# One language model layer on one core: work at the end of a pass placed outside the flag branch, between two passes

## The chip, the cores and the metric

One core of a Trainium2 chip. The metric is the device time of one execution in microseconds (us). The engines are TensorE (PE, with its weight loads as PEld), VectorE (DVE), ScalarE (ACT), GpSimd (POOL) and SyncE (SP, which here issues DMAs). Each has its own instruction queue, and they wait for one another through semaphores.

## The reference

Eight sequences of 1024 tokens, width 512. Cut to what matters:

```python
h = W_adapted[x]                                    # rows of an embedding table, 64 of them adapted
n = layernorm(h)
B_ssm, C_ssm, delta_bias = split(n @ Wx)            # 128, 128 and 32 columns
delta = softplus(delta_bias[..., :, None] + B_ssm[..., None, :])
hst = exp(delta_t * A) * hst + delta_t * delta_t    # scan over 1024 steps, 32 heads x 128 states
y = einsum('blhn,bln->blh', hs, C_ssm)
h = h + ((y + n * Dp) * sigmoid(n @ Wg + bg)) @ Wo
n2 = layernorm(h)
logits = n2 @ Wr + br                               # the router: 128 of 1024 tokens of each sequence
weights, idx = top_k(logits, 128)
h[idx] += softmax(weights) * (gelu(n2[idx] @ W1 + b1) @ W2 + b2)
```

## The kernel before

The kernel is a software pipeline over the 8 batches (sequences). The function `passes` runs the body `one` for pass -1 to pass 9. Pass b does four things side by side, each for another batch: `pre` (embedding rows, layernorm, projections and gate of batch b + 1), `ssm` (the 32 scans of batch b), `post` (output projection, second layernorm and router logits of batch b - 1) and `ffn` (router and feed-forward of batch b - 2). Passes 3 to 6 are a hardware loop (`Fori`, line 236); the others are written out. All engines go through the same 32 steps h of a pass, one head per step, and the order on each engine's queue is the order of the code.

One head h goes through four engines. PE adds the head's column of `db_parts` to `ps_z` (`next_z`, line 655; for head 0 after a fresh start from `br_raw`, line 648). ScalarE takes Exp of `ps_z` into `u` (line 518), squares the u of the head before (`square`, line 481), takes Ln (line 527) and the decay of the head before (`decay`, line 487). VectorE scans the head two steps back (`scan`, line 937). PE contracts four heads at a time into `ps_y` (line 668), and VectorE picks the diagonal from it (`pick`, lines 952 and 957). So after step 31 of a pass, square and decay of head 31 and scans of heads 30 and 31 are left over.

`db_parts` holds the head values of a batch, split in a high part (line 473, a ScalarE copy of `db_raw`) and a low part (line 943, a VectorE subtraction). PE can begin head 0 of the new batch when both are there.

The softplus has two forms. VectorE sets a flag at step 31 (`careful_i`, line 1059), and the helper `either` lets ScalarE and VectorE each wait for it, load it into a register (line 223) and branch (line 224): the body for large values with `careful=True`, or the plain one. Every pass with `ssm` (0 to 7) begins so on these two engines. The other three engines run without a branch. With the inputs here the plain body runs.

In the kernel before, the leftovers stand inside the branch bodies. ScalarE's body begins with the high part and ends with `square(31)` and `decay(31)`. VectorE's body begins with `scan(b - 1, 30)`, the low part, `scan(b - 1, 31)`; then the steps follow. In step 0 with `ffn`, the router of batch b - 2 places its logits on a diagonal (`one_hot`, line 875), which PE broadcasts (line 741), ScalarE copies to `logit_row` (line 495, ahead of the Exp of the same step) and VectorE ranks (lines 881 to 897, steps 2 to 4).

POOL and SP enter a pass by themselves: POOL gathers the embedding rows of the next batch (line 376), lays the adapted rows over them (line 384), and VectorE takes their statistics (line 999).

Of the kernel before, what the change touches and what calls it, by code (L numbers as in the profile page):

```python
# [71 lines left out]
def build(nc, ids, W, delta_t, train_row, train_col, Wx, Wg, bg, Wo, A_t, Dp, Wr, br, W1, b1_t, W2, b2, out):  # L72
# [7 lines left out]
    with ctx:  # L80
# [134 lines left out]
        def either(eng, one):  # L215

            def run(b, ssm=False, **parts):
                if not ssm:
                    one(b, **parts)
                    return  # L220
# [5 lines left out]
                with eng.Else():  # L226
                    one(b, ssm=True, **parts)
            return run
# [235 lines left out]
        def _(act):  # L464
            act.preload_act_table_set(NATURAL_LOG_EXP)
            act.wait_ge(s_split, 1)

            def one(b, pre=False, ssm=False, before=False, post=False, ffn=False, careful=False):
                if ssm:

                    wait(act, s_pe, TILES * (b + 1))
                    wait(act, s_z, 2 * H * b)
                    act.activation(db_parts[:, :], db_raw[:, :], ACT.Copy).then_inc(s_dbh, 1)

                def square(h):

                    i = H * b + h
                    wait(act, s_d, i + 1)
                    if h % GROUP == 0:
                        wait(act, s_y, 2 * (GROUPS * b + h // GROUP - 1))  # L480
                    act.activation(x[:, h // GROUP % 2, h % GROUP, :], u[:, h % USLOTS, :], ACT.Square).then_inc(s_xa, 1)  # L481

                def decay(h):
                    i = H * b + h
                    wait(act, s_d, i + 1)
                    wait(act, s_scan, H * b + a_free(h))
                    act.activation(a[:, h % ASLOTS, :], u[:, h % USLOTS, :], ACT.Exp, scale=a_t[:, h:h + 1]).then_inc(s_a, 1)  # L487

                for h in range(H):
# [10 lines left out]
                    if ssm:  # L500
# [18 lines left out]
                        if h and not on_pool(h - 1):  # L519
                            square(h - 1)  # L520
# [8 lines left out]
                    if ssm:  # L529
                        if h:  # L530
                            decay(h - 1)
# [80 lines left out]
                if ssm:  # L612
                    if not on_pool(H - 1):
                        square(H - 1)
                    decay(H - 1)
# [4 lines left out]
            passes(act, either(act, one))  # L620
# [164 lines left out]
        def _(dve):  # L785
# [77 lines left out]
            def router(b, step, count):  # L863
# [9 lines left out]
                if step == 0:  # L873
                    dve.wait_ge(s_lg, TILES * (b + 1))
                    dve.tensor_tensor(one_hot[:, :, :], ident[:, :].unsqueeze(1).broadcast_to([P, TILES, P]),
                                      logit[:, :].unsqueeze(2).broadcast_to([P, TILES, P]), ALU.mult).then_inc(s_dg, 1)
                    for q in (0, 3):
                        chain(dve.memset(rank[:, q, :], 0.0))
# [49 lines left out]
            def one(b, pre=False, ssm=False, before=False, post=False, ffn=False, careful=False):  # L928
                def scan(c, h):
                    i = H * c + h  # L930
                    s = x[:, h // GROUP % 2, h % GROUP, :]
                    wait(dve, s_a, i + 1)
                    if on_pool(h):
                        wait(dve, s_xp, POOL_HEADS * c + pool_heads(h))
                    else:
                        wait(dve, s_xa, (H - POOL_HEADS) * c + h + 1 - pool_heads(h))
                    dve.tensor_tensor_scan(s, a[:, h % ASLOTS, :], s, 0.0, ALU.mult, ALU.add).then_inc(s_scan, 1)  # L937

                if before:
                    scan(b - 1, H - 2)  # L940
                if ssm:
                    wait(dve, s_dbh, b + 1)
                    dve.tensor_tensor(db_parts[H:2 * H, :], db_raw[H:2 * H, :], db_parts[H:2 * H, :].bitcast(F32), ALU.subtract)\
                       .then_inc(s_dbl, 1)

# [15 lines left out]
                if before:  # L961
                    scan(b - 1, H - 1)
# [108 lines left out]
            passes(dve, either(dve, one))  # L1071
# [34 lines left out]
```

## Time and profile before

| | |
|---|---|
| median of 3 runs | 1930.39 us (1928.75 to 1944.18) |
| the profiled execution | 1926.18 us |
| its span, first to last instruction | 1924.4 us |
| busy: PE, DVE, ACT, POOL | 1388.8, 1439.9, 1358.1, 605.6 us |
| 256 scans (line 937) | 624.5 us busy, 2440 ns each |
| chain that ended last | PE 46%, issue 17%, DVE 16%, ACT 16% |

A row of the timeline gives the start, the length, the engine, the line, the operation, what is written and read, the shapes, and in brackets how long the engine stood idle before it and what ended that. "issue" means that the engine waited for nothing that the profile shows. A name with q (DVEq, ACTq) is the engine's sequencer, which handles waits, registers and branches itself and puts the rest in the engine's queue. In the chain of waits each row is a start, a length and what filled it.

### The profile page before, as it was taken

Reading aid. Unit: us, or ns where it says so; the run is one execution under the profiler, and the core shown is the slowest. Engines: PE = TensorE matmul, PEld = TensorE weight load, DVE = VectorE, ACT = ScalarE, POOL = GpSimd, SP = SyncE. Lnnn points to the kernel's source line nnn. Section 1 sums busy time; section 2 is a strip of 40 time slices with the busy share of each in tenths; the row PEclk is TensorE's granted clock in tenths of the full one; section 3 lists DMA queues with packets and bytes.
Section 4 is the critical chain, followed back from the end, with each engine's and each line's share of the span. In section 5 each row is a group of like instructions: output and inputs, shape, how many; then the busy total and the mean of one; then the engine's idle time right before and its main releaser. Section 6 shows DMA issues by size and latency. Waiting matters only on the chain.

```text
span 1924.4 us, 27926 instructions
## 1 busy us (share of the span) xinstructions
PE 1388.8 (72%) x9218; PEld 959.5 (50%) x9218; DVE 1439.9 (75%) x1950; ACT 1358.1 (71%) x1993; POOL 605.6 (31%) x451
## 2 busy tenths in 40 slices
PE   1858858873999559983899559983799648837735
PEld 1635636651775337651675237651676336416433
DVE  6347769997897688886898698886898689983340
ACT  0479989995698659984798669984798659931101
POOL 3423115532343324423343224412434012212200
PEclk9968869985799759995899769995799759968858
DMA  3322113422265415543264414543264314524624
GB/s 112 126 66 78 50 62 104 143 96 91 66 204 156 130 44 158 156 149 94 72 207 155 133 39 150 169 137 100 72 198 153 116 33 132 165 89 143 194 66 136
DMA packets 140694, 228.27 MB, mean 119 GB/s; under 512 B 18240, under 2 KB 51520, under 8 KB 140516
## 3 DMA queue, kind: packets, MB, share of 16 engines
q1 hardware_dynamic: 128436, 205.02, 33.2%
q0 software_dynamic: 12080, 21.15, 4.4%
q8 instruction: 79, 1.29, 0.3%
q14 instruction: 99, 0.81, 0.1%
HBM read 156.74 MB, written 86.11 MB: 126 GB/s over the span
## 4 chain that ended last, share of the span: by engine, by line
PE 46%; issue 17%; DVE 16%; ACT 16%; DMA 2%; POOL 1%; DVEq 1%; ACTq 0%; SPq 0%; POOLq 0%
PE ps_t L637 9%; PE ps_b L637 7%; PE ps_z L655 5%; PE ps_p L637 5%; PE ps_f L778 5%; DVE states L937 4%; PE ps_f L771 4%; ACT u L518 4%; PE ps_y L668 4%; ACT decay L487 3%; ACT u L527 3%; DVE one_hot L894 2%; PE ps_b L706 2%; DVE one_hot L891 2%; PE ps_x L687 1%
## 5 line engine op out<-in xcount | busy, mean ns | idle before, releaser
L937 DVE TENSOR_TENSOR_SCAN states<-decay,states 128x1024 f32<-128x1024 f32 x256 | 624.5, 2440 | 128.2 <-ACT decay L487 69.3
L655 PE MATMUL ps_z<-db_parts,head_sel 64*128 64x512 f32 x512 | 219.0, 512 | 210.2 <-ACT u L518 132.6
L518 ACT ACTIVATE u<-ps_z 128x1024 f32<-128x1024 f32 x256 | 261.5, 1022 | 100.2 <-PE ps_z L655 100.1
L487 ACT ACTIVATE decay<-u,a_t 128x1024 f32<-128x1024 f32 x256 | 293.4, 1146 | 0.0
L481 ACT ACTIVATE states<-u 128x1024 f32<-128x1024 f32 x256 | 270.6, 1057 | 0.0
L527 ACT ACTIVATE u<-u 128x1024 f32<-128x1024 f32 x256 | 270.2, 1056 | 0.3
L655 PEld LDWEIGHTS ps_z<-db_parts,head_sel 64*128 64x128 f32 x512 | 88.9, 216 | 309.5 <-ACT u L518 176.9
L432 POOL TENSOR_TENSOR q_xd<-q_xd,y_now 128x512 f32<-128x512 f32 x64 | 84.0, 1312 | 432.3 <-DMA q_xd<-skip 430.7
L417 POOL TENSOR_TENSOR xn<-xn,dp_row 128x512 f32<-128x512 f32 x64 | 100.3, 1568 | 302.0 <-PE ps_x L687 301.8
L668 PE MATMUL ps_y<-states,c_now 128*32 128x128 f32 x4096 | 164.3, 310 | 37.5 <-DVE picked L952 35.3
L668 PEld LDWEIGHTS ps_y<-states,c_now 128*32 128x32 f32 x4096 | 122.8, 124 | 91.7 <-issue 58.8
L440 POOL TENSOR_TENSOR q_h<-q_h,x 128x512 f32<-128x512 f32 x64 | 94.1, 1470 | 202.0 <-DVE x L1031 202.0
L778 PE MATMUL ps_f<-ffn_w,hid 128*128 128x512 f32 x256 | 130.2, 634 | 16.9 <-DMA ffn_w<-W 12.4
L771 PE MATMUL ps_f<-fxt,ffn_w 128*128 128x128 f32 x1024 | 133.3, 286 | 6.2 <-DMA ffn_w<-W 4.4
L771 PEld LDWEIGHTS ps_f<-fxt,ffn_w 128*128 128x128 f32 x1024 | 127.2, 199 | 15.3 <-issue 7.5
L436 POOL TENSOR_TENSOR q_gate<-q_gate,q_xd 128x512 f32<-128x512 f32 x64 | 113.9, 1780 | 15.8 <-DMA q_gate<-gates 7.9
L637 PE MATMUL ps_t<-wg_hi,xt_hi 128*128 128x512 f32 x256 | 118.9, 464 | 0.0
L384 POOL DMA_INDIRECT emb<-adapted,row_now x64 | 79.6, 1244 | 114.1 <-DMA emb<-W,id_now 101.7
L980 DVE TENSOR_TENSOR yt_lo<-ps_b,yt_hi 128x512 fp32r<-128x512 f32 x64 | 44.1, 689 | 91.4 <-ACT yt_hi L548 91.4
L637 PE MATMUL ps_t<-wg_hi,xt_lo 128*128 128x512 f32 x256 | 111.8, 437 | 0.0
L637 PE MATMUL ps_t<-wg_lo,xt_hi 128*128 128x512 f32 x256 | 111.2, 434 | 0.0
L637 PE MATMUL ps_b<-wo_hi,yt_hi 128*128 128x512 f32 x256 | 110.0, 430 | 1.4 <-DVE yt_lo L980 1.4
(168 smaller groups left out, 2821.5 us busy)
## 6 DMA issues: line engine op xcount, KB each, us to landing
ffn_w<-W SPq DMA_DIRECT2D x128, 512.0 KB, 4.2
embedded<-emb SPq DMA_DIRECT2D x64, 256.0 KB, 2.6
skip<-xn SPq DMA_DIRECT2D x64, 256.0 KB, 3.3
gates<-gate SPq DMA_DIRECT2D x64, 256.0 KB, 4.2
q_xd<-skip SPq DMA_DIRECT2D x64, 256.0 KB, 4.0
q_gate<-gates SPq DMA_DIRECT2D x64, 256.0 KB, 4.5
q_h<-embedded SPq DMA_DIRECT2D x64, 256.0 KB, 2.9
normed<-x SPq DMA_DIRECT2D x64, 256.0 KB, 4.2
```

What stands on the lines that cost most here:

```text
L417: pool.tensor_tensor(xn[:, t % 2, :], xn[:, t % 2, :], dp_row[:, :], ALU.mult).then_inc(s_xd, 1)
L436: pool.tensor_tensor(q_gate[:, t % 2, :], q_gate[:, t % 2, :], q_xd[:, 0, :], ALU.mult).then_inc(s_yf, 1)
L481: act.activation(x[:, h // GROUP % 2, h % GROUP, :], u[:, h % USLOTS, :], ACT.Square).then_inc(s_xa, 1)
L487: act.activation(a[:, h % ASLOTS, :], u[:, h % USLOTS, :], ACT.Exp, scale=a_t[:, h:h + 1]).then_inc(s_a, 1)
L518: act.activation(now, z, ACT.Exp).then_inc(s_zr, 1)
L527: act.activation(now, now, ACT.Ln, bias=1.0).then_inc(s_d, 1)
L637: last = pe.matmul(psum, lhs[:, k, :], rhs[:, k, :], start=(k == 0 and j == 0), stop=(k == KC - 1 and j == 2 and not more))
L655: pe.matmul(ps_z[:, half, :], head_sel[:, h:h + 1].broadcast_to([2 * H, P]), db_parts[:, DM * half:DM * half + DM], start=False, stop=True ...
L668: last = pe.matmul(ps_y[BLK * q:BLK * q + BLK, P * j:P * j + P], cc[:, BLK * k:BLK * k + BLK], x[:, g % 2, :, BLK * k:BLK * k + BLK], star ...
L771: last = pe.matmul(ps_f[:, col:col + P], w[:, k, P * f:P * f + P], fxt[:, k, :], start=(k == 0), stop=(k == KC - 1))
L778: last = pe.matmul(ps_f[:, :], hid[:, f, :], w[:, j, :], start=(f == 0), stop=(f == FT - 1))
L937: dve.tensor_tensor_scan(s, a[:, h % ASLOTS, :], s, 0.0, ALU.mult, ALU.add).then_inc(s_scan, 1)
```

## The change

`either` gets a second function, `close`, which runs behind the two bodies, outside the branch, at the end of the pass. ScalarE's `close` holds the high part of the next batch's `db_parts` (with `pre`), then square and decay of head 31. VectorE's holds the scan of head 30, the low part, the router's diagonal (with `post`) and the scan of head 31. The functions `square`, `decay` and `scan` move out of `one` with no change but the batch as an argument. The wait values count for the next pass, where the work was at that pass's start before. No instruction of an engine or DMA is added or removed in the plain path.

```diff
--- before.py
+++ after.py
@@ -212,11 +212,12 @@
             if not isinstance(b, int):
                 eng.sem_inc(s_passed[eng.engine], 1)
 
-        def either(eng, one):
+        def either(eng, one, close):
 
             def run(b, ssm=False, **parts):
                 if not ssm:
                     one(b, **parts)
+                    close(b, **parts)
                     return
                 eng.wait_ge(s_flag, b + 1)
                 plain(eng, b)
@@ -225,6 +226,7 @@
                     one(b, ssm=True, careful=True, **parts)
                 with eng.Else():
                     one(b, ssm=True, **parts)
+                close(b, ssm=True, **parts)
             return run
 
         def passes(eng, one):
@@ -465,26 +467,32 @@
             act.preload_act_table_set(NATURAL_LOG_EXP)
             act.wait_ge(s_split, 1)
 
+            def square(b, h):
+
+                i = H * b + h
+                wait(act, s_d, i + 1)
+                if h % GROUP == 0:
+                    wait(act, s_y, 2 * (GROUPS * b + h // GROUP - 1))
+                act.activation(x[:, h // GROUP % 2, h % GROUP, :], u[:, h % USLOTS, :], ACT.Square).then_inc(s_xa, 1)
+
+            def decay(b, h):
+                i = H * b + h
+                wait(act, s_d, i + 1)
+                wait(act, s_scan, H * b + a_free(h))
+                act.activation(a[:, h % ASLOTS, :], u[:, h % USLOTS, :], ACT.Exp, scale=a_t[:, h:h + 1]).then_inc(s_a, 1)
+
+            def close(b, pre=False, ssm=False, before=False, post=False, ffn=False):
+                if pre:
+
+                    wait(act, s_pe, TILES * (b + 2))
+                    wait(act, s_z, 2 * H * (b + 1))
+                    plain(act, b)
+                    act.activation(db_parts[:, :], db_raw[:, :], ACT.Copy).then_inc(s_dbh, 1)
+                if ssm:
+                    square(b, H - 1)
+                    decay(b, H - 1)
+
             def one(b, pre=False, ssm=False, before=False, post=False, ffn=False, careful=False):
-                if ssm:
-
-                    wait(act, s_pe, TILES * (b + 1))
-                    wait(act, s_z, 2 * H * b)
-                    act.activation(db_parts[:, :], db_raw[:, :], ACT.Copy).then_inc(s_dbh, 1)
-
-                def square(h):
-
-                    i = H * b + h
-                    wait(act, s_d, i + 1)
-                    if h % GROUP == 0:
-                        wait(act, s_y, 2 * (GROUPS * b + h // GROUP - 1))
-                    act.activation(x[:, h // GROUP % 2, h % GROUP, :], u[:, h % USLOTS, :], ACT.Square).then_inc(s_xa, 1)
-
-                def decay(h):
-                    i = H * b + h
-                    wait(act, s_d, i + 1)
-                    wait(act, s_scan, H * b + a_free(h))
-                    act.activation(a[:, h % ASLOTS, :], u[:, h % USLOTS, :], ACT.Exp, scale=a_t[:, h:h + 1]).then_inc(s_a, 1)
 
                 for h in range(H):
 
@@ -517,7 +525,7 @@
                         else:
                             act.activation(now, z, ACT.Exp).then_inc(s_zr, 1)
                         if h and not on_pool(h - 1):
-                            square(h - 1)
+                            square(b, h - 1)
                         if careful:
                             wait(act, s_sp, i + 1)
                             act.sem_inc(s_zr, 1)
@@ -528,7 +536,7 @@
 
                     if ssm:
                         if h:
-                            decay(h - 1)
+                            decay(b, h - 1)
                         if h == 5:
                             wait(act, s_y, 2 * GROUPS * b)
                             act.activation(cc[:, :], c_raw[:, :], ACT.Copy).then_inc(s_cc, 1)
@@ -609,15 +617,11 @@
                             wait(act, s_hc, HALF // 2 * (b - 1))
                             act.activation(hid[:, :, :], hid[:, :, :], ACT.Gelu).then_inc(s_gelu, 1)
                             act.preload_act_table_set(NATURAL_LOG_EXP)
-                if ssm:
-                    if not on_pool(H - 1):
-                        square(H - 1)
-                    decay(H - 1)
                 if ssm and not careful:
                     act.sem_inc(s_abs, 2 * H)
                     act.sem_inc(s_l1, H)
 
-            passes(act, either(act, one))
+            passes(act, either(act, one, close))
 
 
         @block.tensor
@@ -871,9 +875,6 @@
 
                 flat = logit_row[:, :, :].rearrange("p k n -> p (k n)")
                 if step == 0:
-                    dve.wait_ge(s_lg, TILES * (b + 1))
-                    dve.tensor_tensor(one_hot[:, :, :], ident[:, :].unsqueeze(1).broadcast_to([P, TILES, P]),
-                                      logit[:, :].unsqueeze(2).broadcast_to([P, TILES, P]), ALU.mult).then_inc(s_dg, 1)
                     for q in (0, 3):
                         chain(dve.memset(rank[:, q, :], 0.0))
                 if step == 2:
@@ -925,23 +926,33 @@
                     dve.tensor_copy(idx[:, :], ps_f[:, 2:4]).then_inc(s_ix, 1)
                     assert count[0] == CHAIN, count
 
-            def one(b, pre=False, ssm=False, before=False, post=False, ffn=False, careful=False):
-                def scan(c, h):
-                    i = H * c + h
-                    s = x[:, h // GROUP % 2, h % GROUP, :]
-                    wait(dve, s_a, i + 1)
-                    if on_pool(h):
-                        wait(dve, s_xp, POOL_HEADS * c + pool_heads(h))
-                    else:
-                        wait(dve, s_xa, (H - POOL_HEADS) * c + h + 1 - pool_heads(h))
-                    dve.tensor_tensor_scan(s, a[:, h % ASLOTS, :], s, 0.0, ALU.mult, ALU.add).then_inc(s_scan, 1)
-
-                if before:
-                    scan(b - 1, H - 2)
+            def scan(c, h):
+                i = H * c + h
+                s = x[:, h // GROUP % 2, h % GROUP, :]
+                wait(dve, s_a, i + 1)
+                if on_pool(h):
+                    wait(dve, s_xp, POOL_HEADS * c + pool_heads(h))
+                else:
+                    wait(dve, s_xa, (H - POOL_HEADS) * c + h + 1 - pool_heads(h))
+                dve.tensor_tensor_scan(s, a[:, h % ASLOTS, :], s, 0.0, ALU.mult, ALU.add).then_inc(s_scan, 1)
+
+            def close(b, pre=False, ssm=False, before=False, post=False, ffn=False):
                 if ssm:
-                    wait(dve, s_dbh, b + 1)
+                    scan(b, H - 2)
+                if pre:
+                    wait(dve, s_dbh, b + 2)
+                    plain(dve, b)
                     dve.tensor_tensor(db_parts[H:2 * H, :], db_raw[H:2 * H, :], db_parts[H:2 * H, :].bitcast(F32), ALU.subtract)\
                        .then_inc(s_dbl, 1)
+                if post:
+                    wait(dve, s_lg, TILES * b)
+                    plain(dve, b)
+                    dve.tensor_tensor(one_hot[:, :, :], ident[:, :].unsqueeze(1).broadcast_to([P, TILES, P]),
+                                      logit[:, :].unsqueeze(2).broadcast_to([P, TILES, P]), ALU.mult).then_inc(s_dg, 1)
+                if ssm:
+                    scan(b, H - 1)
+
+            def one(b, pre=False, ssm=False, before=False, post=False, ffn=False, careful=False):
 
                 def pick(c, g, half):
 
@@ -958,8 +969,6 @@
                                       picked[:, :].rearrange("p (t h c) -> p t h c", h=GROUP, c=BLK), axis=AX.X, op=ALU.add)\
                        .then_inc(s_yr, 1)
 
-                if before:
-                    scan(b - 1, H - 1)
                 count = [0]
                 for h in range(H):
                     g, left = h // GROUP, h % GROUP
@@ -1068,7 +1077,7 @@
                 if ssm and not careful:
                     dve.sem_inc(s_sp, H)
 
-            passes(dve, either(dve, one))
+            passes(dve, either(dve, one, close))
 
 
 def kernel(**inputs):
```

## Rows read from the trace of the kernel before

**Rows 1.** The page, section 1: busy time, share of the span, instructions of each engine.

```profile
PE 1388.8 (72%) x9218; PEld 959.5 (50%) x9218; DVE 1439.9 (75%) x1950; ACT 1358.1 (71%) x1993; POOL 605.6 (31%) x451
```

**Rows 2.** Waits of the whole run: engine, line, releaser: us in total, times, longest.

```profile
DVE states L937 <- issue: 58.5, 7, 10.2
ACT db_parts L473 <- issue: 44.0, 8, 6.9
```

**Rows 3.** Timeline of VectorE, end of pass 4 and start of pass 5.

```profile
1082.37 0.14 DVE L1059 CAST careful_i<-small 1x1 int32<-1x1 f32 x1
...
1092.47 2.29 DVE L937 TENSOR_TENSOR_SCAN states<-decay,states 128x1024 f32<-128x1024 f32 x1 [9.96 <-issue]
1094.79 1.22 DVE L943 TENSOR_TENSOR db_parts<-db_raw,db_parts 32x1024 fp32r<-32x1024 f32 x1
...
1098.25 0.66 DVE L952 TENSOR_TENSOR picked<-ps_y,diag 128x512 f32<-128x512 f32 x1
...
1099.55 1.21 DVE L875 TENSOR_TENSOR one_hot<-ident,logit 128x1024 f32<-128x1024 f32 x1
...
1107.40 2.29 DVE L937 TENSOR_TENSOR_SCAN states<-decay,states 128x1024 f32<-128x1024 f32 x1 [6.60 <-ACT decay L487]
```

**Rows 4.** Timeline of ScalarE at the same boundary.

```profile
1081.58 1.14 ACT L487 ACTIVATE decay<-u,a_t 128x1024 f32<-128x1024 f32 x1
1087.84 1.06 ACT L473 ACTIVATE db_parts<-db_raw 64x1024 fp32r<-64x1024 f32 x1 [5.12 <-issue]
1097.46 1.02 ACT L518 ACTIVATE u<-ps_z 128x1024 f32<-128x1024 f32 x1 [8.56 <-PE ps_z L655]
```

**Rows 5.** Timeline of PE at the same boundary.

```profile
1096.06 1.22 PE L655 MATMUL ps_z<-db_parts,head_sel 64*128 64x512 f32 x2 [10.77 <-DVE db_parts L943]
...
1100.82 2.08 PE L741 MATMUL ps_f<-one_hot,ones 128*128 128x512 f32 x2 [1.07 <-DVE one_hot L875]
```

**Rows 6.** Chain of waits at the same boundary: start, us, what.

```profile
1082.63 2.92 issue
...
1086.46 5.83 issue
```

**Rows 7.** Line 236, the loop's branch, same boundary: count, ns, first and last start.

```profile
L236 ACTq COMPARE_BRANCH  x1: 45/45/45, 1080.0 to 1080.0; - x1
```

**Rows 8.** Chain of waits at the start of pass 1.

```profile
269.03 0.02 DVEq L207
...
269.91 1.23 DVE db_parts L943
```

**Rows 9.** Timeline of ScalarE: first Exp of passes 0 to 4, 6 and 7.

```profile
115.34 1.02 ACT L518 ACTIVATE u<-ps_z 128x1024 f32<-128x1024 f32 x1 [2.56 <-PE ps_z L655]
...
272.43 1.02 ACT L518 ACTIVATE u<-ps_z 128x1024 f32<-128x1024 f32 x1 [3.55 <-PE ps_z L655]
...
442.25 1.02 ACT L518 ACTIVATE u<-ps_z 128x1024 f32<-128x1024 f32 x1 [4.72 <-PE ps_z L655]
...
661.53 1.02 ACT L518 ACTIVATE u<-ps_z 128x1024 f32<-128x1024 f32 x1 [5.66 <-PE ps_z L655]
...
879.49 1.02 ACT L518 ACTIVATE u<-ps_z 128x1024 f32<-128x1024 f32 x1 [8.80 <-PE ps_z L655]
...
1315.76 1.02 ACT L518 ACTIVATE u<-ps_z 128x1024 f32<-128x1024 f32 x1 [7.49 <-PE ps_z L655]
...
1530.87 1.02 ACT L518 ACTIVATE u<-ps_z 128x1024 f32<-128x1024 f32 x1 [4.14 <-PE ps_z L655]
```

**Rows 10.** Timeline of VectorE at the start of pass 8.

```profile
1712.27 1.22 DVE L881 TENSOR_REDUCE small<-logit_row 128x1 f32<-128x1024 f32 x1 [5.52 <-ACT logit_row L495]
```

**Rows 11.** Timeline of POOL at the start of pass 5.

```profile
1095.90 1.01 POOL L384 DMA_INDIRECT emb<-adapted,row_now  x1 [0.30 <-issue]
```

**Rows 12.** Timeline of VectorE, step 3 of pass 5.

```profile
1123.77 1.28 DVE L999 BATCH_NORM_STATS2 stats<-emb 128x6 f32<-128x512 f32 x2
```

**Rows 13.** DMA issues from 1084 to 1125 us: median us to landing.

```profile
emb<-adapted,row_now POOLq DMA_INDIRECT x4, 2.8
```

## The prediction

> **What bounds the kernel now.** I began with the page's busy shares: VectorE 75%, PE 72%, ScalarE 71% [rows 1]. No engine is full, so the place to look is where all of them stand still together. The waits of the whole run name one: VectorE stood 58.5 us before the scans with no releaser in the profile (7 times), and ScalarE 44.0 us before the copy into db_parts (8 times) [rows 2]. Both stand where a pass ends and the next begins with the flag branch.
>
> I then read one such boundary, from pass 4 to pass 5, engine by engine. VectorE casts the flag at 1082.37 and next starts an instruction at 1092.47, 9.96 us later. Then come the second-last scan, the low part of db_parts, the last scan, a pick and the diagonal at 1099.55, and after that it idles until scan 0 of the new batch at 1107.40 [rows 3]. ScalarE ends the last decay at 1082.7, copies db_parts at 1087.84, stands 8.56 us until the first Exp at 1097.46 [rows 4]. PE waits 10.77 us for the low part, and later 1.07 us for the diagonal [rows 5]. So one dependent line sets the time: flag, branch, scan 30, low part, z of head 0, Exp, z of head 1, broadcast of the diagonal, logit copy, Exp and decay, scan 0. The chain of waits shows what VectorE's gap is made of: 2.92 us after the loop's back branch and 5.83 us after the flag's compare and branch, with no releaser [rows 6]. Behind scan 0 VectorE runs the router without a gap that matters, so scan 0 carries the whole pass: what it gains, the pass gains.
>
> **The fetch after the branch.** The engine queues hold work that runs while their sequencer is already past a branch. ScalarE's sequencer took the loop's back branch at 1080.0 [rows 7], while decay 31 began only at 1081.58 [rows 4]: two activations were still to start. VectorE never has anything queued there, because the flag that its sequencer waits for is its own last instruction. That VectorE's sequencer can run ahead too is seen elsewhere: at 269.03 it had passed a later wait, and the low part that stands before that wait started at 269.91 [rows 8].
>
> The Trainium skill, Runtime: NRT & Kernel Launch, Instruction fetch mechanics, says that a taken branch to a target outside the two-page window stops the engine until the page is fetched. The 5.83 us agrees with it. The Trainium skill, Advanced Engine Details and Errata, Control Flow Timing, puts a compare-and-branch at about 108 ns; by that alone VectorE's gap would hold next to nothing to hide, and only the reordering below would be left. The trace decides for the fetch.
>
> **The change part by part.**
>
> *ScalarE.* The copy into db_parts moves from behind the branch to the end of the pass, ahead of square 31 and decay 31. Its waits (tile 7's evacuation, z of head 31) are over by then, since ScalarE itself has done Exp 31 and head 7's evacuation. It delays decay 31 by its own 1.06 us [rows 4]; scan 31, which waits for it, comes later on VectorE anyway (below). The flag comes at 1082.5 in both, so the branch ends where the copy started before, at 1087.84. In its place stands the Exp of head 0, if z is there.
>
> *VectorE.* After the cast at 1082.37 to 1082.51 come scan 30 (2.29), the low part (1.22), the diagonal (1.21) and scan 31 (2.2, from the end of the low part at 1096.0 to the pick at 1098.25) without a wait: to 1084.9, 1086.1, 1087.3 and 1089.5 [rows 3]. The diagonal waits for the logits, which VectorE has itself just finished.
>
> *PE.* z of head 0 needs the low part, and the Exp came 1.4 us after it started on PE (1096.06 to 1097.46) [rows 4, 5]. So z allows the Exp at 1086.1 + 1.4 = 1087.5, and ScalarE's branch, 1087.84, sets it. Gain at the Exp: 1097.46 - 1087.84 = 9.62. This is the old idle of 8.56 plus the 1.06 of the copy, and I use that form for the other boundaries.
>
> *The diagonal.* PE's broadcast no longer waits 1.07 us for it [rows 5], since it is done at 1087.3, before z of head 1. That takes scan 0 from 9.94 us behind the Exp to 8.87. At this boundary scan 0 could start at 1087.84 + 8.87 = 1096.7 instead of 1107.40.
>
> *Is VectorE there in time?* Its sequencer can leave for the branch once decay 31 is done (1082.7 + 1.06 = 1083.8). Adding its 9.96 us of gap [rows 3] gives 1093.8, while the queued work runs to 1089.5. The pick (1.3 us, 1098.25 to 1099.55 [rows 3]) ends at 1095.1, before 1096.7. If VectorE did not run ahead, the gap would start at 1089.5 and scan 0 at 1089.5 + 10.0 + 1.3 = 1100.8, 4.1 us late. I take the first [rows 7, 8] and keep the second for the range. The Trainium skill, Advanced Engine Details and Errata, Engine Queue Depths, gives VectorE a depth of 8. By it the three instructions behind scan 30 fit, and the sum stays the larger one; no run here shows the depth.
>
> *The sum.* First Exps of the seven other boundaries idle 2.56, 3.55, 4.72, 5.66, 8.80, 7.49 and 4.14 us [rows 9]; with 8.56 that is 45.5. Eight copies of 1.06 add 8.5. z leads the branch by only 0.3 us at the boundary read; I let the branch set the Exp at the other seven too, which may cost some tenths where VectorE gets its inputs late. Diagonal: the six entries with a router, 6 x 1.07 = 6.4. Pass 8 has no branch, but the diagonal there moves ahead of the last scan (2.2) and the pick (1.3): 3.5 more, as the router waits for it (5.52 us of idle before its row maximum [rows 10]). Total 45.5 + 8.5 + 6.4 + 3.5 = 63.9 us.
>
> Bounds: ScalarE's gap at the branch averages 44.0 / 8 = 5.5 us and is 6.9 at most [rows 2]; where the code comes to lie elsewhere it may be as far from the old one as these two, 1.4 us: 8 x 1.4 = 11 each way. The scans, the copy and the subtraction are the same instructions, so their durations stay. Nothing is added except a wait or two and counters, of 0.02 to 0.1 us. The moved edits issue no DMA and pass no DMA queue.
>
> The sum is against the profiled execution, 1926.18 (span 1924.4): 1862.3. The median of the runs, 1930.39, stands 4.2 above that, and the forecast is of such a median: 1930.4 - 63.9 = **1866** with the half left off.
>
> **Rivals.**
>
> *A. VectorE's fetch starts only when its queue is empty.* Against it speaks VectorE's lead [rows 8], for it that no row shows VectorE past a branch with work queued. Cost 4.1 at the three entries with a back branch; without that branch's 2.92 us at most 1.2 at the others, of which I count three: 12.3 + 3.6 = 16 us. Time 1866 + 16 = 1882.
>
> *B. The shift is eaten by what does not move with it.* POOL gathers the next batch's embedding rows from the pass's start, free of the flag. Its second overlay is issued by 1096.9 [rows 11], and VectorE takes the rows at 1123.77 [rows 12]; after the change at 1113.1. Landing takes a median of 2.8 us [rows 13], so 13 us are left. Were the rows to land 18 us later, 5 us would be lost at six entries: 1866 + 30 = 1896.
>
> *C. The join behind the two bodies costs a fetch of its own.* Now the work stands behind the join, where before only semaphore counts, the back branch or the next flag wait stood; the two gaps on VectorE belong to the branches themselves [rows 6]. One like the 5.83 us, paid on VectorE ahead of scan 30, would take 8 x 5.8 = 46.4 back: 1866 + 46.4 = 1912, no change that can be told.
>
> *D. Slower.* The same place: if that fetch is as long as both of VectorE's together, 9.96 us, the entries cost 8 x 9.96 = 79.7 against 63.9 gained: 1930.4 + 15.8 = 1946. It decides from 63.9 / 8 = 8.0 us per entry. The longest idle with no releaser before a scan is 10.2 us [rows 2] and holds two fetches, which is why I think little of it. The Trainium skill, in the Runtime section named above, calls prefetch purely sequential; a body that falls through to the join has then nothing to fetch, and no run here shows the join alone.
>
> **Numbers.** Forecast 0.68, A 0.14, B 0.08, C 0.06, D 0.04. The range takes in the forecast with its 11 us below, and A with a little above: 1855 to 1887, which leaves B, C and D out, 0.18. About 1% is what a measurement can tell from no change: under 1911 is faster. Forecast, A and B are (0.90), C is the same (0.06), D is slower (0.04).
>
> **What would show it.** In the changed profile: the copy into db_parts with no idle in front of it; the first Exp within 0.5 us of the end of ScalarE's branch gap, and no 8 us wait for z; z of head 0 some 5 us behind the cast; scan 0 about 9 us behind the Exp; VectorE's idle between scan 31 and the pick near 4 us in the loop (10 if A holds); no wait of PE for the diagonal; a pass of some 208 us instead of 218. Wrong would be: an idle before scan 30 (C, D), an idle of VectorE on the embedding rows (B), or a first Exp that waits for z still.

## The result, and the profile after

The changed kernel takes 1863.3 us (median; 1858.1 to 1867.0) against 1931.4 for the kernel before. The ratio is 0.963, with a 95% interval of 0.958 to 0.968. The forecast was 1866 and the range 1855 to 1887. The profiled execution took 1864.22 us with a span of 1862.5.

The page, section 1, of the kernel after answers to [rows 1]. The work is the same; VectorE's share rises only because the span is shorter.

```profile
span 1862.5 us, 27950 instructions
...
PE 1384.3 (74%) x9218; PEld 956.4 (51%) x9218; DVE 1441.0 (77%) x1950; ACT 1357.5 (73%) x1993; POOL 617.8 (33%) x451
```

The waits of the whole run (engine, line, releaser: us in total, times, longest) answer to [rows 2]. Neither of its two rows is left. VectorE's scans now wait for decays, and 18.5 us with no releaser stand before picks. ScalarE's gap behind the branch now stands before the first Exp: 21.9 us with no releaser, nearly all of it in passes 0, 2, 3 and 7, while in the loop the profile puts it down to z, in the first row. The last row is that of rival B.

```profile
ACT u L526 <- PE ps_z L659: 71.9, 31, 12.9
...
DVE states L937 <- ACT decay L482: 52.8, 26, 10.5
...
ACT u L526 <- issue: 21.9, 5, 6.2
...
DVE picked L963 <- issue: 18.5, 6, 5.1
...
DVE stats L1008 <- DMA emb<-adapted,row_now: 13.1, 4, 4.0
```

VectorE's timeline from pass 4 to pass 5 answers to [rows 3] (start, us, engine, line, operation, then the idle time before it and what ended that). From the cast to scan 0 it was 25.03 us; it is 14.29. Four instructions run behind the cast without a gap, and what is left of the stall stands between scan 31 and the pick.

```profile
1051.27 0.14 DVE L1068 CAST careful_i<-small 1x1 int32<-1x1 f32 x1
1051.56 2.29 DVE L937 TENSOR_TENSOR_SCAN states<-decay,states 128x1024 f32<-128x1024 f32 x1
1053.88 1.22 DVE L945 TENSOR_TENSOR db_parts<-db_raw,db_parts 32x1024 fp32r<-32x1024 f32 x1
1055.13 1.22 DVE L950 TENSOR_TENSOR one_hot<-ident,logit 128x1024 f32<-128x1024 f32 x1
1056.27 2.28 DVE L937 TENSOR_TENSOR_SCAN states<-decay,states 128x1024 f32<-128x1024 f32 x1
1063.65 0.69 DVE L963 TENSOR_TENSOR picked<-ps_y,diag 128x512 f32<-128x512 f32 x1 [5.10 <-issue]
...
1065.56 2.29 DVE L937 TENSOR_TENSOR_SCAN states<-decay,states 128x1024 f32<-128x1024 f32 x1 [0.47 <-ACT decay L482]
```

ScalarE at the same boundary answers to [rows 4]: the copy has no idle in front of it, and the first Exp follows decay 31 after 4.15 us.

```profile
1049.53 1.04 ACT L490 ACTIVATE db_parts<-db_raw 64x1024 fp32r<-64x1024 f32 x1
...
1051.43 1.14 ACT L482 ACTIVATE decay<-u,a_t 128x1024 f32<-128x1024 f32 x1
1056.71 1.02 ACT L526 ACTIVATE u<-ps_z 128x1024 f32<-128x1024 f32 x1 [4.15 <-PE ps_z L659]
```

PE answers to [rows 5]: z of head 0 waits 0.80 us for the low part where it waited 10.77, and the broadcast (L745) waits for nothing.

```profile
1055.15 0.73 PE L659 MATMUL ps_z<-db_parts,head_sel 64*128 64x512 f32 x2 [0.80 <-DVE db_parts L945]
...
1058.93 2.08 PE L745 MATMUL ps_f<-one_hot,ones 128*128 128x512 f32 x2
```

The chain of waits there (start, us, what) says what bounds this place now: ScalarE's gap behind its flag branch, up to the Exp.

```profile
1052.45 0.04 ACTq L225
1052.49 3.98 issue
1056.47 0.05 ACTq L207
...
1056.71 1.03 ACT u L526
```

The timeline above puts the Exp's idle down to z, but z ends on PE at 1055.88 (1055.15 + 0.73), and ScalarE's sequencer moves again only at 1056.47. So the gap, not z, ends last here, by some 0.6 us.

The DMA queues speak for what fills such a gap: q14 carries blocks of instructions. In the 14.29 us from the cast to scan 0 (window 1051.27 to 1065.56) it moved 8 (packets, MB, share of 16 engines):

```profile
q14 instruction: 8, 0.07, 1.3%
```

In the 185.8 us inside the pass that follow, from scan 0 to scan 29 (window to 1251.34), it moved only 6:

```profile
q14 instruction: 6, 0.05, 0.1%
```

In the kernel before it is 7 in 25.03 us and 6 in 188.4. The profile does not say which engine a block is for. That the gaps are fetches, as the text below calls them, rests on these counts and is not shown gap by gap.

For a balance of the whole span I cut it at starts of scans in VectorE's timeline (L937, 32 a pass): to the first scan, the seven entries (scan 29 of a pass to scan 0 of the next), the eight insides (scan 0 to scan 29), and the tail. The experiments below are read by the same cut.

| us | to first scan | 7 entries | 8 insides | tail | span |
|---|---|---|---|---|---|
| before | 121.7 | 191.0 | 1382.7 | 229.2 | 1924.4 |
| after | 118.0 | 132.8 | 1386.3 | 225.4 | 1862.5 |
| gain | 3.7 | 58.2 | -3.7 | 3.8 | 62.0 |

### The profile page after: what moved, and what is told of

Read it like the earlier page. It is cut to its first block, busy times and chain, and to the rows that moved or that the text cites. A ratio compares the mean times of both kernels' runs of the same rounds, so it can differ in the third digit from the quotient of the medians.

```text
span 1862.5 us, 27950 instructions
## 1 busy us (share of the span) xinstructions
PE 1384.3 (74%) x9218; PEld 956.4 (51%) x9218; DVE 1441.0 (77%) x1950; ACT 1357.5 (73%) x1993; POOL 617.8 (33%) x451
## 4 chain that ended last, share of the span: by engine, by line
PE 48%; ACT 17%; issue 17%; DVE 14%; DMA 2%; POOL 1%; ACTq 0%; DVEq 0%; SPq 0%; POOLq 0%
PE ps_t L641 8%; PE ps_b L641 8%; PE ps_z L659 6%; PE ps_p L641 5%; PE ps_f L782 5%; PE ps_f L775 4%; ACT u L526 4%; PE ps_y L672 4%; ACT decay L482 4%; ACT u L535 4%; DVE states L937 3%; DVE one_hot L895 2%; PE ps_b L710 2%; DVE one_hot L892 2%; PE ps_x L691 1%
## 5 line engine op out<-in xcount | busy, mean ns | idle before, releaser
L937 DVE TENSOR_TENSOR_SCAN states<-decay,states 128x1024 f32<-128x1024 f32 x256 | 623.8, 2437 | 53.6 <-ACT decay L482 52.8
L434 POOL TENSOR_TENSOR q_xd<-q_xd,y_now 128x512 f32<-128x512 f32 x64 | 88.2, 1377 | 427.6 <-DMA q_xd<-skip 426.1
L442 POOL TENSOR_TENSOR q_h<-q_h,x 128x512 f32<-128x512 f32 x64 | 90.2, 1410 | 208.5 <-DVE x L1040 208.5
L556 ACT ACTIVATE yt_hi<-ps_b 128x512 fp32r<-128x512 f32 x64 | 38.2, 597 | 104.9 <-PE ps_b L710 104.9
L378 POOL DMA_INDIRECT emb<-W,id_now x64 | 106.7, 1667 | 19.7 <-issue 13.9
L963 DVE TENSOR_TENSOR picked<-ps_y,diag 128x512 f32<-128x512 f32 x128 | 86.5, 676 | 30.8 <-issue 18.5
```

The costliest lines, as they stand in the source:

```text
L378: pool.indirect_dma_start(emb[:, t % 4, :], None, W, bass.IndirectOffsetOnAxis(id_now[:, t:t + 1], 0)).then_inc(s_g1[p % 2], 16)
```

## Experiments

**ScalarE's part alone.** One theory has the gain in ScalarE's copy, freed from the fetch; the other says that VectorE's low part, still behind its own fetch, holds z anyway.

```diff
 # VectorE; from the changed kernel
 def close(b, pre, ssm, before, post, ffn):
-    scan(b, H - 2); low part; diagonal; scan(b, H - 1)
+    pass
 def one(b, ...):
+    if before: scan(b - 1, H - 2)
+    if ssm: low part
+    if before: scan(b - 1, H - 1)
 # the diagonal back in the router's step 0
```

> ScalarE's part of the change alone: the high part ahead of square 31 and decay 31, all outside the branch; VectorE as before the change. Theory (z of head 0 must be ready before ScalarE's branch ends): the low part still stands behind VectorE's fetch, so the first Exp stays where it was, 1925 to 1932. Rival (the copy's 1.06 us taken from behind ScalarE's branch at 8 entries is a gain by itself): 1921.

It took 1922.8 us beside 1931.6 for before; the entries are 192.3 us, none of the 58.2 gained. This one execution lies nearer the rival's 1921 than the theory's 1925 to 1932, but the kernel before ranged from 1922.2 to 1933.8 beside it, so the time alone decides nothing. The trace does. ScalarE's timeline from pass 4 to pass 5 shows the stall that was expected: the copy is early, and the Exp waits 13.83 us for z. Only the first scan came 4.2 us sooner.

```profile
1072.62 1.04 ACT L490 ACTIVATE db_parts<-db_raw 64x1024 fp32r<-64x1024 f32 x1
...
1089.47 1.02 ACT L526 ACTIVATE u<-ps_z 128x1024 f32<-128x1024 f32 x1 [13.83 <-PE ps_z L659]
```

**The split behind the branch, the rest ahead of it.** This undoes the copy and the low part alone.

```diff
 # ScalarE's close and VectorE's close
-    if pre: high part (ScalarE), low part (VectorE)
 # one(b), on each of the two, first of all
+    if ssm: high part (ScalarE), low part (VectorE)
```

> The changed kernel with both halves of the head value split put back behind the branch; square, decay, both scans and the diagonal stay moved. Theory (readiness of z of head 0 is what counts): the first Exp is again about 15 us behind the cast in the loop, since the low part waits for VectorE's fetch; left are the diagonal's terms: 1912 to 1922. Rival (hiding VectorE's scans and diagonal behind the fetch is the gain): 1870 to 1880.

1914.3 us in one execution, beside 1930.7 for before; the entries are 171.4. The other moves without the split give 20 of the 58 us. VectorE's timeline from pass 4 to pass 5: the low part comes 10.8 us behind the cast, and scan 0 is 22.3 us behind it.

```profile
1072.70 0.14 DVE L1066 CAST careful_i<-small 1x1 int32<-1x1 f32 x1
...
1083.51 1.22 DVE L952 TENSOR_TENSOR db_parts<-db_raw,db_parts 32x1024 fp32r<-32x1024 f32 x1 [4.91 <-issue]
...
1094.98 2.29 DVE L936 TENSOR_TENSOR_SCAN states<-decay,states 128x1024 f32<-128x1024 f32 x1 [8.78 <-ACT decay L482]
```

**Without the diagonal's move.** The forecast's own term for it is 6.4 + 3.5 us; the new trace says that it would now stand behind a fetch, which is dearer.

```diff
 # VectorE
 def close(...):
-    if post: diagonal
 # router, step 0
+    dve.wait_ge(s_lg, TILES * (b + 1)); diagonal
```

> The changed kernel with the router's diagonal put back behind the branch, into step 0; the rest stays moved. By the prediction's own term the diagonal is worth 6 x 1.07 + 3.5 = 9.9 us, so about 1873. Read from the trace after the change it is worth more: VectorE's first pick starts 12.2 us behind the flag's cast in the loop (three entries) and 7.0 to 8.4 us elsewhere, so a diagonal behind the pick is done at 14.9 us (9.6 to 11) where PE is free for it at about 7.6 (8.9): 3 x 7.2 + 3 x 1.5 + 3.5 = 30 us, about 1893. Rival: the diagonal is hidden either way, 1863.

1895.8 us, ratio to before 0.981 (0.977 to 0.985). The entries rise from 132.8 to 160.1 and the tail from 225.4 to 229.3: the diagonal is worth 27.3 + 3.9 us, not 6.4 + 3.5. PE and then ScalarE at the boundary of pass 5 show why: the broadcast waits 7.65 us for a diagonal behind VectorE's fetch, and the logit copy stands idle 9.71 us in ScalarE's queue, with the second Exp behind it.

```profile
1079.49 2.08 PE L745 MATMUL ps_f<-one_hot,ones 128*128 128x512 f32 x2 [7.65 <-DVE one_hot L879]
```

```profile
1069.78 1.02 ACT L526 ACTIVATE u<-ps_z 128x1024 f32<-128x1024 f32 x1 [3.92 <-PE ps_z L659]
...
1081.60 0.60 ACT L503 ACTIVATE logit_row<-ps_f 128x512 f32<-128x512 f32 x1 [9.71 <-PE ps_f L745]
1082.13 1.02 ACT L526 ACTIVATE u<-ps_z 128x1024 f32<-128x1024 f32 x1
```

**Scan 31 back behind the branch.** Is the gain that VectorE's work is hidden behind its fetch, or that z gets its inputs early?

```diff
 # VectorE
 def close(...):
-    if ssm: scan(b, H - 1)
 def one(b, ...):
+    if before: scan(b - 1, H - 1)
```

> The changed kernel with the scan of head 31 put back behind the branch; scan 30, the split and the diagonal stay moved. Theory (the chain over z of head 0 and ScalarE's branch sets scan 0): VectorE has slack, so next to nothing changes, 1862 to 1869; first Exp 5 to 6.6 us behind the cast as in the changed kernel. Rival (the gain is VectorE's work hidden behind its own fetch): 2.2 us less hidden at each of 8 entries, 1881. It also shows whether the gap at VectorE's back branch in the loop, 5.75 us after the change against 2.93 before, follows the end of the work queued in front of it: then it becomes about 3.6 us, ending with the diagonal.

1869.3 us (1859.6 to 1870.7), ratio 0.968 (0.965 to 0.972), no difference from after that can be told, and far from the 1881 of the rival, so the gain is not that scan 31 is hidden. The entries, read in its profiled execution as in all these kernels, are 135.5, 2.8 more. VectorE in its trace idles 6.69 us ahead of the moved scan, and scan 0 starts 15.32 us behind the cast instead of 14.29.

```profile
1047.41 0.14 DVE L1068 CAST careful_i<-small 1x1 int32<-1x1 f32 x1
...
1059.18 2.29 DVE L937 TENSOR_TENSOR_SCAN states<-decay,states 128x1024 f32<-128x1024 f32 x1 [6.69 <-issue]
...
1062.73 2.28 DVE L937 TENSOR_TENSOR_SCAN states<-decay,states 128x1024 f32<-128x1024 f32 x1
```

**VectorE's queue emptied ahead of the branch.** This forces what rival A supposed: VectorE's sequencer waits for scan 31 before it reaches the branch.

```diff
 # VectorE, end of close
     if ssm:
         scan(b, H - 1)
+        wait(dve, s_scan, H * (b + 1)); plain(dve, b)
```

> The changed kernel with a wait on VectorE's own last scan at the end of the pass, so that its sequencer reaches the back branch and the flag only with an empty queue. Theory: this is rival A's price. In the loop the pick starts 15 to 18 us behind the cast instead of 12.2, scan 0 2.6 to 5.4 us later at three entries, about 2 us at the entry of pass 1, nothing to 0.4 us at the others: 1873 to 1882. Rival (VectorE already waits for an empty queue in the changed kernel): no change, 1863.

1873.2 us, ratio 0.970 (0.967 to 0.974). The entries are 136.3: rival A's condition costs 3.5 us there, 4.9 at the three with a back branch less 1.4 at the others, where the forecast priced it at 16. The median is 9.9 us above that of after, more than the entries explain; the intervals of the two ratios overlap. The pick starts 14.21 us behind the cast (12.38 in after), not some 17, because the gap itself was shorter.

```profile
1049.85 0.14 DVE L1070 CAST careful_i<-small 1x1 int32<-1x1 f32 x1
...
1054.84 2.28 DVE L937 TENSOR_TENSOR_SCAN states<-decay,states 128x1024 f32<-128x1024 f32 x1
1064.06 0.69 DVE L965 TENSOR_TENSOR picked<-ps_y,diag 128x512 f32<-128x512 f32 x1 [6.93 <-issue]
...
1065.42 2.29 DVE L937 TENSOR_TENSOR_SCAN states<-decay,states 128x1024 f32<-128x1024 f32 x1
```

**The flag earlier.** If ScalarE's branch sets the first Exp, a flag that is cast sooner should let it come sooner.

```diff
 # VectorE, pass b
-    if pre and h == FLAG_STEP + 2: flag sum, cast
     ... end of step FLAG_STEP + 1, behind the scaling of fx:
+    if pre and h == FLAG_STEP + 1: flag sum, cast
 # close
-    scan(b, H - 2); low part
+    low part; scan(b, H - 2)
```

> The changed kernel with the flag's sum and cast at the end of step 30 instead of in step 31, and the low part ahead of scan 30. Theory: in the changed kernel ScalarE's branch, released by the flag, sets the first Exp at the entries without a back branch (6.1 to 6.6 us behind the cast, z ready at 5.0). An earlier flag lets ScalarE go up to 2.7 us earlier there, and z keeps pace: some 2.5 us at passes 2, 3 and 7; in the loop ScalarE's own back branch ends as the flag comes, so nothing: 1853 to 1859. Rival (z is what sets the first Exp): the low part 2.3 us earlier gains 2 us at every entry, 1847. Rival (neither binds): 1863.

1856.7 us (1855.7 to 1859.9), ratio 0.962 (0.959 to 0.965), which can't be told from after. The entries fell by 16.0 us to 116.8, more than expected: 3.8 to 4.3 us each at the entries of passes 2, 3 and 7, 1.6 at that of pass 1, and only 0.2 to 1.2 each at the three with a back branch, which speaks against the rival that put 2 us at every entry. But the insides rose by 12.3, to 1398.6, in the slowest of the kernel's four executions.

**Matmuls added to PE.** PE runs the router's neighbourhood at half clock (0.50 in the windows shown further below). Extra matmuls whose results nothing reads were put there, to see whether busier PE gets the clock back sooner and shortens the insides.

```diff
 # PE, step 4
+    wait(pe, s_ge, TILES * (b + 1))
+    for _ in range(28): pe.matmul(ps_t, wg_hi[:, 0, 0:P], wg_hi[:, 0, :])
 # the third kernel only: 8 more ahead of step 5's slot product, 6 behind it
```

With the matmuls alone:

> The changed kernel with 28 matmuls added on PE in step 4 of passes 2 to 6, into a product's PSUM tile before the product overwrites it, where PE otherwise idles behind the router. Their results are not used. Question: is the spread of the gain over the passes (-1 to +14 us, where scan 0 gained 4 to 11) PE's clock? Theory: PE's clock is granted at half from the boundary until some 50 to 60 us into a pass, and the first tile's products (3.5 and 4.9 us against 2.0 and 2.8 at the full level) then lie on the path. With PE busy just before, the clock is full there: about 3 us less in five passes, 1840 to 1855. Rival (the clock is off the path): 1863, or a few us more by the added work.

With the early flag too:

> The early flag and the 28 added matmuls together. Theory: both gains add up, being at different places of the pass: 1832 to 1850.

With 14 more around the next product, without the early flag:

> The changed kernel with matmuls whose results are not used at three places of passes 2 to 6: 28 in step 4, 8 ahead of the router's slot product in step 5 and 6 behind it, so that PE stays busy up to the first gate product. In the run with the 28 alone PE's clock fell to half again between its end and that product, which then took 4.4 us against 2.8 at the full level. Theory (the inside of a pass, from scan 0 to scan 29, is as long as PE's time at half clock makes it): the gate product runs at the full level and the inside of passes 2 to 6 goes from 188.2 us on average to about 186: 1848 to 1856. Rival (the length inside a pass has another cause): 1863 or above.

1872.7, 1857.1 and 1861.8 us. The mean granted clock rose from 0.83 to 0.841 in the first and to 0.847 in the third, but the insides did not fall: 1391.0, 1393.7 and 1388.3, beside 1386.3 in after and 1398.6 with the early flag. None of the three expected ranges is met, and what sets the length of an inside is not settled by these runs.

**The loop written out.** The loop over passes 3 to 6 becomes four copies, so no engine takes its back branch: with the early flag, and alone.

```diff
-            with eng.Fori(3, B - 1) as b:
+            for b in range(3, B - 1):
                 one(b, pre=True, ssm=True, before=True, post=True, ffn=True)
```

With the early flag:

> The kernel with the early flag, with the loop over passes 3 to 6 written out instead of run by a back branch. In the early-flag run scan 0 follows scan 29 of the pass before after 17.5 to 18.8 us at the three entries with a back branch, and after 15.9 to 16.0 elsewhere. Theory (ScalarE's back branch sets those three): 16 us at all, 3 x 2 = 6 us less, and the clock inside the passes may take it back or add as much: 1850, from 1844 to 1857. Rival (something else in the loop sets them): no change, 1857.

Alone:

> The changed kernel with the loop over passes 3 to 6 written out and nothing else. There ScalarE's flag branch took 3.8 us in the loop and 5.3 to 5.6 in the written-out passes, and the flag, not the back branch, released it. Theory: the three entries become like those of passes 3 and 7 (scan 29 to scan 0 in 20.3 us instead of 18.7): 5 us longer, 1863 to 1870. Rival (the back branch is on the path): 2 to 3 us less at three entries, 1855.

The first is the best of the study: 1840.1 us (1837.0 to 1844.6), ratio 0.954 (0.950 to 0.959), 23 us under after and 4 under the lowest time expected. Its entries are 111.1 us in sum, 21.7 less than in after; those of passes 2 to 7 take 15.9 to 16.0 each, as the theory had it. Against the early flag in the loop, the profiled executions differ by 20.3 us, of which only 5.7 lie in the entries and 11.6 in the insides, whose length no run explains. ScalarE and VectorE from pass 4 to pass 5 show what became of the entries: the Exp starts 0.74 us after decay 31 ends, so ScalarE's idle there is nearly gone, and VectorE stands 0.69 us before the pick.

```profile
1036.74 1.13 ACT L482 ACTIVATE decay<-u,a_t 128x1024 f32<-128x1024 f32 x1
1038.61 1.02 ACT L526 ACTIVATE u<-ps_z 128x1024 f32<-128x1024 f32 x1 [0.73 <-PE ps_z L659]
```

```profile
1030.51 0.14 DVE L1075 CAST careful_i<-small 1x1 int32<-1x1 f32 x1
...
1036.58 1.22 DVE L943 TENSOR_TENSOR db_parts<-db_raw,db_parts 32x1024 fp32r<-32x1024 f32 x1
...
1044.13 0.69 DVE L963 TENSOR_TENSOR picked<-ps_y,diag 128x512 f32<-128x512 f32 x1 [0.69 <-issue]
...
1047.87 2.29 DVE L937 TENSOR_TENSOR_SCAN states<-decay,states 128x1024 f32<-128x1024 f32 x1 [2.30 <-ACT decay L482]
```

Written out alone it is 1864.0 us, ratio 0.967 (0.963 to 0.971), as after. Its entries are 135.7. The three that lost the back branch are 0.65 to 1.23 us longer than in after, so its absence shortens none of them.

## Why the prediction was right, and where it was not

**The dependent line held.** The cast is at 1051.27 and the first Exp at 1056.71, 5.44 us later. The forecast had 1087.84 - 1082.37 = 5.47. ScalarE's branch sets it, as forecast: the chain shows its 3.98 us of gap end at the Exp. From the Exp to scan 0 it is 8.85 us; forecast 8.87. In the run that empties VectorE's queue, the low part at the entry of pass 6 starts 2.61 us behind the cast, as in after, but ScalarE idles 5.17 us there instead of 3.69, and the Exp comes 6.47 us behind the cast instead of 4.98: it follows the branch. Only at the entry of pass 1 did z set the Exp; scan 30 waited 2.51 us for ScalarE's decay there, and the low part and z came behind it. With the split undone on both engines the entries are 171.4 us, and with ScalarE's part alone 192.3: most of the gain needs the split in front on both. VectorE's half of the split can't be moved alone, as the low part is computed from ScalarE's copy.

**The sum held for the entries and the tail.** First scan and entries gained 3.7 + 58.2 = 61.9 us, against 45.5 + 8.5 + 6.4 = 60.4. Entry by entry, pass 0 first, by the same cut: 3.7, 4.0, 6.8, 7.5, 11.2, 10.7, 11.4 and 6.5 us, where the idle of the first Exp [rows 4, 9] plus 1.06, and 1.07 from pass 2 on, had given 3.6, 4.6, 6.9, 7.8, 10.9, 10.7, 9.6 and 6.3. The tail gained 3.8 against 3.5, and the wait of pass 8's row maximum went from 5.52 [rows 10] to 2.02 us. A pass of the loop (scan 0 to scan 0) takes 204.3 to 210.5 us, where some 208 were forecast.

**"What it gains, the pass gains" is the step that failed.** Taken pass by pass it does not hold: the insides changed by +5.1 us in pass 1, -2.5 and -2.6 in passes 4 and 5, +1.8 in pass 6 and +2.4 in pass 7. Over all passes this took 3.7 us back, so the sum of 63.9 came out as 62.0 between the two profiled executions (68.1 between the medians). 3.7 us is less than the 8.9 by which the executions of the changed kernel differ among themselves, so that the change itself lengthened the insides is not shown; that the insides came out nearly even is luck, as the forecast had no term for them. In the early flag's kernel the same step would have failed badly: 16.0 gained in the entries, 12.3 given back in the profiled execution, and 6.6 left between the medians.

The windows show one place where an inside stretches. In passes 5 and 6 of the kernel after, from 20 us behind scan 0 (stretch, length, then busy time with the count on PE, PEld, VectorE, ScalarE and POOL, PE's granted clock, DMA share, GB/s):

```profile
1085.56:1095.56 10.00, 1.55 (x4) 0.50 (x2) 9.49 (x24) 7.74 (x9) 5.68 (x5) 0.50 0.30 92
1095.56:1105.56 10.00, 9.32 (x69) 7.89 (x70) 9.31 (x23) 3.95 (x4) 1.38 (x2) 0.67 0.04 14
1105.56:1115.56 10.00, 10.00 (x73) 7.05 (x72) 9.22 (x12) 9.66 (x15) 7.94 (x6) 1.00 0.37 107
...
1289.81:1299.81 10.00, 1.54 (x4) 0.50 (x2) 9.48 (x24) 7.73 (x9) 5.54 (x5) 0.50 0.32 99
1299.81:1309.81 10.00, 9.20 (x48) 8.28 (x52) 8.49 (x21) 3.95 (x4) 1.50 (x2) 0.50 0.03 9
1309.81:1319.81 10.00, 10.00 (x52) 6.86 (x44) 6.06 (x10) 5.64 (x10) 2.15 (x4) 0.63 0.09 28
```

PE is idle for most of both first rows, at 0.50 (1.2 GHz). Then it is as busy in both passes, but in pass 5 the clock is back at 1.00 (2.4 GHz) by the third row, and in pass 6 it is at 0.63 there. PE does 69 + 73 matmuls in the one pass and 48 + 52 in the other. The scans show the rest: pass 6 takes 190.3 us inside (1269.81 to 1460.08), pass 5 185.8 (1065.56 to 1251.34). In passes 2 to 6 over all thirteen kernels, an inside grows by 0.3 to 0.5 us for each us in which PE was busy at half clock (worked out pass by pass; correlations 0.90 to 0.97). That is a correlation; the runs that raised the mean clock brought no time, so it is not shown to be the cause.

**VectorE's fetch: the end was right, its parts were not.** It does run ahead. The branch rows of line 238, the loop's, have VectorE's sequencer at 1052.7, while scan 30 ran and three instructions were still queued:

```profile
L238 DVEq COMPARE_BRANCH  x1: 63/63/63, 1052.7 to 1052.7; - x1
...
L238 DVEq FUSED_REGOPS  x1: 51/51/51, 1058.5 to 1058.5; - x1
```

So the gap starts where the forecast put it, and three queued instructions fit the depth of 8 that the Trainium skill (Advanced Engine Details and Errata, Engine Queue Depths) has for VectorE; no larger number is read here. But the back branch now took 5.8 us instead of 2.92 [rows 6], up to about the end of scan 31 (1058.55), and the flag branch about 4.0 instead of 5.83. The sum was 10.95 us from branch to pick, against the 9.96 taken over: VectorE idled 5.10 us where some 4 were forecast. That two wrong parts came so near the old sum is luck. It cost nothing, as scan 0 waited another 0.47 us for its decay, 0.19 at the entry of pass 4 and none at that of pass 6, where VectorE was only just in time. The forecast's price for rival A carried the old gap into a place where it is shorter; emptying the queue cost 3.5 us at the entries, not 16.

**The diagonal's 6.4 us** is its share of the sum along the old line, not what its move is worth. With the other moves made and this one not, the diagonal stands behind VectorE's fetch, and its absence costs 27.3 us at the entries. No run moved it alone on top of the kernel before. The terms of a sum along one dependent line don't price its parts one by one.

**Rivals B to D.** Scan 30 starts 0.15 us after the cast ends, and 0.06 to 0.15 us at all entries from pass 2 on, so the join costs no fetch there (C, D). The Trainium skill (Runtime: NRT & Kernel Launch, Instruction fetch mechanics) calls prefetch purely sequential and names the taken branch as what breaks it; the trace agrees, with 0.15 us at most where the body falls through to the join. B did not come: VectorE waits 13.1 us for the embedding rows in the whole run, 4 times, which is what it waited in the kernel before.

## What to carry to other kernels

When a data-dependent branch stops an engine's sequencer, put work that doesn't depend on its outcome in front of it on every engine of the dependent line; moved on ScalarE alone it brought nothing to the entries here. Then look at what sets the branch's own time: with the flag cast earlier and the loop written out, the same work took another 23 us less. And check the gain against the length of what follows it, not only against the stall that went: a stage that starts sooner need not last as long as before.

## What had not been expected

A taken branch has no fixed price. The loop's back branch cost VectorE 2.92 us with an empty queue before the change [rows 6] and 2.8 in the run that emptied the queue, 5.8 with three instructions queued, and 3.8 to 4.0 with two (scan 31 behind the branch). There it lasted to about the end of the queued work, but that is no rule: with the early flag, again with three instructions queued, it took 2.9 to 4.7 us, and at the entry of pass 6 it was over at 1258.3, while scan 31 ran to 1261.07.

```profile
L238 DVEq COMPARE_BRANCH  x1: 56/56/56, 1255.3 to 1255.3; - x1
L238 DVEq FUSED_REGOPS  x1: 51/51/51, 1258.3 to 1258.3; - x1
```

So the number of queued instructions alone does not set it, and what does is open.

At the three entries with a back branch, a flag branch gap on VectorE was 5.8 to 6.2 us before, about 4.0 after, and 2.8 to 2.9 with the queue emptied first. No run took apart what shortens it; with the queue emptied, ScalarE's own gaps were also over before VectorE's began, so that the two engines' fetches hinder each other is a rival that stands untested. All of these are far above the 108 ns that the Trainium skill (Advanced Engine Details and Errata, Control Flow Timing) has for a compare-and-branch; the trace shows the back branch's instruction itself at 63 ns, and the rest behind it. Not taken, at the loop's end, the same branch of VectorE let the next instruction of its sequencer start 0.1 us later (1466.2 to 1466.3), which is near that figure.

At the entries without a back branch, of passes 2, 3 and 7, VectorE read the flag while scan 30 still ran, and the stall before the pick shrank to 1.3 us or less. VectorE at the entry of pass 3 (its flag branch stands at 640.9):

```profile
640.90 1.22 DVE L945 TENSOR_TENSOR db_parts<-db_raw,db_parts 32x1024 fp32r<-32x1024 f32 x1
...
646.89 0.69 DVE L963 TENSOR_TENSOR picked<-ps_y,diag 128x512 f32<-128x512 f32 x1 [1.32 <-issue]
```

The kernel with the loop written out alone has insides of 184.8 to 185.2 us in passes 2 to 5 of its profiled execution (1853.5 us, its lowest time), where after has 185.7 to 191.1, but its median is the same; and 28 to 42 matmuls more per pass raised the granted clock without a gain.
